# A maximum tile in the jobs' PSUM bank, and a job inside the step: a change to a decoder layer's order of work

## Chip, cores and metric

The kernel runs on one core of a Trainium2 chip. Times are device microseconds from launch to end. TensorE multiplies matrices into PSUM, a buffer of eight banks (numbered 0 to 7) of 512 floats a partition; VectorE, ScalarE and GpSimd do the rest, and SyncE, ScalarE and GpSimd issue DMAs. Each engine takes its instructions in the order in which they are written and waits on semaphores for the others.

## What is computed

One decoder layer on x (2 x 1024 x 512): self-attention with 16 query and 4 key heads of width 32, cross-attention over 2048 context rows under a mask, and a mixture of 8 experts of which each token takes one. Each stage is added to its input and normed:

```python
x = _layernorm(x + attn(x, ...))            # softmax(q k^T * 32**-0.5) v, then wo
x = _layernorm(x + xattn(x, ctx, mask, ...))  # masked scores are -1e9 (here -2**100 is added)
x = _layernorm(x + ffn(x, ...))             # gate * x @ expert_w[argmax] + expert_b
```

## The kernel before

**Units and steps.** The attention is cut into 32 units: a unit is one key head and 512 query rows with its four query heads. Units 0 to 15 are the self-attention, of 8 steps each (128 keys a step), units 16 to 31 the cross-attention, of 2 steps each: 160 steps in all (`NSTEP`), 128 of them self (`NSELF`). Q and K are split into a high and a low part, so that scores are exact enough in one pass.

**What a step does on TensorE** (lines 1150 to 1178). It makes four score tiles, one a head (`score_tile`, L975; in the cross part L979 and the mask through L981), into banks 0 to 2 in turn; ScalarE takes the exp of each (`exps`, L808), and a score tile waits for the exp three tiles earlier. It also makes four maximum tiles of a later unit (`max_tile`, L956; cross: L961 and L964 with the mask), 13 steps ahead in the self part and 3 in the cross part (`group_at`), into banks 3 and 4 in turn; VectorE reduces each to row maxima (`max_part`, L1237 or L1239), and a maximum tile waits until the tile before it in its bank is reduced. The order is written out by hand: a0 s0 a1 s1 s2 a2 s3 a3 (a for maxima, s for scores), then the jobs of `FILL[n, 0]`, the products of the step before (L997, bank 5), in odd steps the sums of exps of an earlier pair of steps (L1007, bank 6, after GpSimd added the pair's exps, L669), then the jobs of `FILL[n, 1]`.

**Jobs.** All other TensorE work is cut into jobs that a table (`fillers`) gives to steps, and all of them use bank 7 (`BANK_M`), one after the other: `job_at` waits until the job before is taken out of the bank (`mi_free`). Kinds: T transposes a unit's 16 columns of maxima (L1053); ScalarE copies the row out (`copied`, L771) and issues its DMA into row 96 of the unit's queries (`row_of_maxima`, L763), and the unit's first step waits for that DMA (`mrow`). Q, K and CK are projections (L1050, L1061): ScalarE takes the high part (`high`, L757, which waits until the buffer's earlier store has landed), VectorE the low part (`low`, L1254), SyncE stores both (L321, L327). CV are the cross values (L1065, `values`). WO and XWO are output projections (L1082): VectorE adds the residual and takes statistics (`summed`, L1280 to L1288); for every second one ScalarE takes a root (`spread`, L797, with a table load before and after it), VectorE its inverse (`inverse_spread`, L1295), GpSimd norms the rows (L651). TR and TR1 transpose normed rows (L1071, L1089), MT the cross mask, RO is the router (L1092).

**Order on the other engines.** ScalarE in step n: four exps, then (n below 64) the mask counts (`mask_sums`, L834), then its parts of the step's jobs. VectorE: four reductions, then the inverses of the step before, then its parts of the jobs, in one step of a unit the reciprocal of the denominators (L1415), in the cross part reciprocals (L1307). GpSimd: norms, the scaling of a finished unit (L663), in odd steps four pair sums (L669). SyncE: the load of a later unit's queries (L338, 768 KB, released by the last score of the unit before), the next mask load (L352, waits for the mask count of its step), the denominators' round trip through memory (L557, L560, L563, L568, in steps 2, 3, 5 and 6 of a unit), then the jobs' stores.

The step's order as written (L1165 and L1168 to L1170):

```python
for what, j in (("a", 0), ("s", 0), ("a", 1), ("s", 1), ("s", 2), ("a", 2), ("s", 3), ("a", 3)):
    ...
for job in FILL[n, 0]:
    job_at(job)
```

Of the kernel before, what the change touches and what calls it, by code (L numbers as in the profile page):

```python
# [19 lines left out]
T = B * S  # L20
# [18 lines left out]
NSELF = 128  # L39
NSTEP = 160  # L40
# [32 lines left out]
BANK_A = 3  # L73
BANK_O = 5
BANK_L = 6
BANK_M = 7
# [71 lines left out]


BLOCK_STEP = begin(23)  # L150

# [6 lines left out]
def decoder_layer(nc, x, xT, ctxT, mask, wqT, bq, wkT, bk, wvT, bv, woT, bo,  # L158
                  xwqT, xbq, xwkT, xbk, xwvT, xbv, xwoT, xbo, rw, rb, ew, eb, out):
    with ExitStack() as ctx:  # L160
# [581 lines left out]
        def _(act):  # L742
# [55 lines left out]

            def exps(n):
                for h in range(4):  # L800
# [16 lines left out]
            def sums_out(u):  # L817
                act.wait_ge(s["den"], begin(u + 1) // 2)
                if u == 0:
                    act.wait_ge(s["f_ebd"], 32)  # L820
                if u >= 2:
                    if u - 2 < 15:
                        act.wait_ge(s["dn_st"], 16 * (u - 1))
                    else:
                        act.wait_ge(s["att_ok"], u - 1)
                nc.scalar.activation(dn[:, u % 2, :], ps[:, BANK_L, :], ACT.Copy).then_inc(s["lev"], 1)

            def mask_sums(n):
# [52 lines left out]
            for n in range(NSTEP + 3):  # L881
# [13 lines left out]
                if n < NSTEP:  # L895
                    u, c = STEPS[n]
                    exps(n)
                    if n < 64:
                        mask_sums(n)
                for w in range(2):  # L900
                    for job in FILL[n, w]:
                        if job[0] in ("Q", "CK"):
                            high(job)
                        elif job[0] in ("T", "MT", "TR", "TR1"):
                            copied(job)
                        elif job[0] in ("WO", "XWO") and job[2] % 2:
                            spread(job)
                    if w == 0:
# [29 lines left out]
        def _(pe):  # L938
            mm = nc.tensor.matmul

            def max_tile(g, j):

                u, part, _ = group_unit(g)
                k, a = u % 4, 4 * g + j
                bank = BANK_A + a % 2
                n = 4 * part + j
                if n == 0:
                    pe.wait_ge(s[f"q_ld{u % 3}"], 16 * (u // 3 + 1))
                    pe.wait_ge(s[f"k_ld{k}"], 16 * (u // 8 + 1))
                    if u % 8 == 0 and u >= 16:  # L950
                        pe.wait_ge(s["m_eq"], 4 * (u // 8 - 1))
                if a >= 2:
                    pe.wait_ge(s["a_red"], a - 1)
                if u < 16:
# [56 lines left out]
            def job_at(job):  # L1011
# [5 lines left out]
                elif m < NL:  # L1017
                    pe.wait_ge(s["mi_free"], m)
                elif kind == "TR1" and job[2] >= 2:
                    pe.wait_ge(s["tr1_ok"], job[2] - 1)  # L1020
# [134 lines left out]
            for n in range(NSTEP + 3):  # L1155
                if n == BLOCK_STEP:
                    general()
                if n < NSTEP:
                    u, c = STEPS[n]
                    g = group_at(n)  # L1160
                    if c == 0:
                        pe.wait_ge(s["mrow"], 16 * (u + 1))
                        if u in (16, 24):
                            pe.wait_ge(s["mi_free"], JOB["MT", u // 8 - 2, 1, 1] + 1)
                    for what, j in (("a", 0), ("s", 0), ("a", 1), ("s", 1), ("s", 2), ("a", 2), ("s", 3), ("a", 3)):  # L1165
                        if what == "s":
                            score_tile(n, j)
                        elif g is not None:  # L1168
                            max_tile(g, j)
                for job in FILL[n, 0]:  # L1170
                    job_at(job)
                if 1 <= n <= NSTEP:
# [47 lines left out]
        def _(dve):  # L1220
# [8 lines left out]
            def max_part(g, j):  # L1229
# [4 lines left out]
                dve.wait_ge(s["a_mm"], a + 1)  # L1234
                bank = BANK_A + a % 2
                if u < 16:
# [60 lines left out]
            def logits(job):  # L1297
                _, t, i = job
                m = JOB[job]
                dve.wait_ge(s["mi_mm"], m + 1)  # L1300
                nc.vector.tensor_tensor(lg[:, 4 * t + i, :], ps[:, job_bank(m), 0:E], rb_s[:, :], ALU.add).then_inc(s["mi_free" if m < NL else "ro_ok"], 1)

            def inverse(u, part):
# [80 lines left out]
            for n in range(NSTEP + 3):  # L1384
# [12 lines left out]
                for w in range(2):  # L1397
                    for job in FILL[n - 1, w] if n else ():
                        if job[0] in ("WO", "XWO") and job[2] % 2:
                            inverse_spread(job)  # L1400
                for w in range(2):
                    for job in FILL[n, w]:
                        if job[0] in ("Q", "CK"):
                            low(job)
                        elif job[0] == "CV":
                            values(job)
                        elif job[0] in ("WO", "XWO"):
                            summed(job)
                        elif job[0] == "RO":
                            logits(job)  # L1410
                if 1 <= u <= 15 and c == 4:
# [128 lines left out]
```

## Time and profile before

| what | us |
|---|---|
| median of 3 runs (1390.58 to 1396.24) | 1394.45 |
| profiled execution | 1393.12 |
| its span, first to last instruction | 1391.0 |
| TensorE busy in it | 1156.1 |
| VectorE, ScalarE, GpSimd busy | 627.1, 557.4, 606.8 |

The mean granted TensorE clock was 0.908 of full speed. The self-attention runs from about 128 to 838 us of the span, the cross-attention from there to about 1200, the experts to the end. A wait is printed with the line that waited, the line that released it, microseconds in total, how often, and the longest. A tile on TensorE consists of a weight load (LDWEIGHTS, shown as PEld) and the matmul; as matmuls overlap, the busy time of one is longer than what it costs in the stream, and the chain of waits shows the latter.

### The profile page before, as it was taken

What the parts mean: (1) busy time and instruction counts of PE and PEld (TensorE: products, weight loads), DVE (VectorE), ACT (ScalarE), POOL (GpSimd) and SP (SyncE); (2) the same over time, 40 slices, a digit from 0 to 9 for tenths busy, and PEclk for the clock granted to TensorE, in tenths of its full rate; (3) what the DMA queues carried; (4) which work ended last, traced back from release to release, by engine and by line L of the source; (5) the groups of instructions that cost most, each with busy time, mean ns of one, the idle gap of its engine ahead of it and who ended that gap; (6) DMA issues with size and microseconds to landing.
All of it is one profiled execution on the core that took longest, in us unless ns stands there. A gap on an engine that the chain in (4) does not pass through costs nothing.

```text
span 1391.0 us, 15326 instructions
## 1 busy us (share of the span) xinstructions
PE 1156.1 (83%) x4977; PEld 545.4 (39%) x5000; DVE 627.1 (45%) x1092; ACT 557.4 (40%) x1161; POOL 606.8 (44%) x495
## 2 busy tenths in 40 slices
PE   5388999998999799987998887888668988771997
PEld 3244444443433334433643333443334444331443
DVE  0156666654455554444465203453435455232354
ACT  0002777765657344443245453342224344310211
POOL 3000666664537356242397364343225354545122
PEclk9777999999999899999999988899889999775899
DMA  8553333351443112343252232113443220105232
GB/s 304 174 171 104 113 116 115 115 157 62 139 153 94 62 46 61 107 133 103 62 156 68 66 89 66 45 46 97 132 138 100 67 54 17 45 0 213 96 110 69
DMA packets 85668, 141.49 MB, mean 102 GB/s; under 512 B 12147, under 2 KB 28147, under 8 KB 85579
## 3 DMA queue, kind: packets, MB, share of 16 engines
q1 hardware_dynamic: 74828, 116.93, 28.2%
q0 software_dynamic: 4544, 14.77, 2.8%
q10 hardware_dynamic: 6208, 8.72, 1.9%
q8 instruction: 44, 0.72, 0.2%
q14 instruction: 44, 0.35, 0.1%
HBM read 89.43 MB, written 51.74 MB: 101 GB/s over the span
## 4 chain that ended last, share of the span: by engine, by line
PE 62%; DMA 13%; DVE 7%; issue 5%; POOL 5%; ACT 4%; SPq 2%; POOLq 0%; ACTq 0%; DVEq 0%
PE ps L956 9%; PE ps L997 9%; PE ps L1082 8%; PE ps L1050 7%; PE ps L975 6%; PE ps L1211 5%; PE ps L1007 4%; DMA qst<-m_row 3%; PE ps L961 3%; DMA k_sc<-area 2%; POOL area L669 2%; DVE m_part L1237 2%; PE ps L979 2%; DMA qst<-q_sc 2%; PE ps L964 2%
## 5 line engine op out<-in xcount | busy, mean ns | idle before, releaser
L669 POOL TENSOR_TENSOR area<-area 128x512 f32<-128x512 f32 x320 | 398.0, 1274 | 367.7 <-PE ps L997 359.5
L808 ACT ACTIVATE area<-ps 128x512 f32<-128x512 f32 x640 | 340.6, 600 | 288.6 <-PE ps L975 157.5
L1237 DVE TENSOR_REDUCE m_part<-ps 128x1 f32<-128x512 f32 x512 | 330.3, 685 | 136.0 <-PE ps L956 135.4
L956 PE MATMUL ps<-kst,qst 96*128 96x512 f32 x512 | 254.1, 501 | 47.2 <-DVE m_part L1237 31.7
L975 PE MATMUL ps<-qst,kst 97*128 97x512 f32 x512 | 188.3, 411 | 25.9 <-ACT area L808 25.8
L956 PEld LDWEIGHTS ps<-kst,qst 96*128 96x128 f32 x512 | 99.4, 195 | 226.5 <-DVE m_part L1237 137.2
L997 PE MATMUL ps<-area,vall 128*32 128x512 f32 x1280 | 177.8, 629 | 0.2 <-issue 0.2
L1239 DVE TENSOR_REDUCE m_part<-ps 128x2 f32<-128x512 f32 x128 | 86.3, 683 | 110.2 <-PE ps L964 70.7
L961 PE MATMUL ps<-kst,qst 96*128 96x256 f32 x256 | 82.1, 407 | 56.9 <-DMA qst<-m_row 23.9
L975 PEld LDWEIGHTS ps<-qst,kst 97*128 97x128 f32 x512 | 98.1, 193 | 57.5 <-ACT area L808 35.6
L663 POOL TENSOR_TENSOR atta<-atta,dn 128x512 f32<-128x512 f32 x17 | 21.6, 1268 | 209.8 <-DVE dn L1307 209.8
L1050 PE MATMUL ps<-xty,area 128*128 128x512 f32 x160 | 77.4, 629 | 14.7 <-DMA xty<-xT_dram 11.0
L1007 PE MATMUL ps<-area,ones 128*32 128x512 f32 x640 | 89.1, 630 | 0.0
L979 PE MATMUL ps<-qst,kst 97*128 97x512 f32 x128 | 83.2, 682 | 5.3 <-ACT area L808 5.3
L961 PEld LDWEIGHTS ps<-kst,qst 96*128 96x128 f32 x256 | 54.4, 224 | 83.2 <-DMA qst<-m_row 29.7
L1211 PE MATMUL ps<-area,atta 128*128 x160 | 73.9, 605 | 0.1
L1082 PE MATMUL ps<-atta 128*128 128x512 f32 x128 | 62.9, 642 | 8.9 <-POOL atta L663 6.8
L1082 PE MATMUL ps<-area,atta 128*128 128x512 f32 x128 | 63.2, 640 | 3.5 <-ACT m_row L771 3.5
L834 ACT ACTIVATE pc<-area,minus 128x256 bf16<-128x256 int32 x128 | 64.7, 522 | 1.2 <-DMA area<-mask_dram 1.2
L1050 PE MATMUL ps<-xty,atta 128*128 128x512 f32 x128 | 60.9, 620 | 3.6 <-DVE area L1254 3.0
L1307 DVE RECIPROCAL dn<-dn 128x128 f32<-128x128 f32 x68 | 59.0, 913 | 0.0
L737 POOL DMA_INDIRECT out_dram<-vall,atta x20 | 19.7, 985 | 82.1 <-DVE vall L1494 82.1
(153 smaller groups left out, 1091.5 us busy)
## 6 DMA issues: line engine op xcount, KB each, us to landing
q_sc<-area SPq DMA_DIRECT2D x96, 256.0 KB
qst<-q_sc SPq DMA_DIRECT2D x32, 768.0 KB, 6.0
area<-mask_dram SPq DMA_DIRECT2D x64, 256.0 KB, 3.7
xs_sc<-pc POOLq DMA_DIRECT2D x8, 774.0 KB, 13.3
atta<-xs_sc SPq DMA_DIRECT2D x20, 258.0 KB, 2.7
xres<-x_dram SPq DMA_DIRECT2D x16, 256.0 KB, 4.6
x_sc<-xres SPq DMA_DIRECT2D x16, 256.0 KB, 2.0
xres<-x_sc SPq DMA_DIRECT2D x16, 256.0 KB, 2.7
```

Source lines behind the costliest of these rows:

```text
L669: nc.gpsimd.tensor_tensor(probs[slot(2 * q)][:, h, :], probs[slot(2 * q)][:, h, :], probs[1][:, h, :], ALU.add).then_inc(s["dadd"], 1)
L808: nc.scalar.activation(probs[slot(n)][:, h, :], ps[:, (4 * n + h) % 3, :], ACT.Exp, scale=SCALE).then_inc(s["exp"], 1)
L956: last = mm(ps[:, bank, :], qst[0:R, u % 3, h, i * P:(i + 1) * P], kst[0:R, k * S + half * 512:k * S + half * 512 + 512], start=True, stop ...
L961: mm(ps[:, bank, i * GK:(i + 1) * GK], qst[0:R, u % 3, h, (2 * f + i) * P:(2 * f + i + 1) * P], kst[0:R, k * S + h * GK:k * S + (h + 1) * ...
L975: mm(ps[:, bank, :], kst[0:R + 1, k * S + c * P:k * S + (c + 1) * P], qst[0:R + 1, u % 3, h, :], start=True, stop=True)\
L979: mm(ps[:, bank, :], kst[0:R + 1, col:col + P], qst[0:R + 1, u % 3, h, :], start=True, stop=True)
L997: last = mm(ps[h * DH:(h + 1) * DH, BANK_O, :], v, probs[slot(n)][:, h, :], start=(c == 0), stop=(c == chunks(u) - 1), skip_group_check=True)
L1007: last = mm(ps[h * DH:(h + 1) * DH, BANK_L, :], ones[:, 0:DH], probs[slot(2 * q)][:, h, :], start=(c == 0), stop=(c == chunks(u) - 2), ski ...
L1050: last = mm(ps[:, bank, :], w[:, k, c0:c0 + P], xt[t][:, k, :], start=(k == 0), stop=(k == KC - 1))
L1082: last = mm(ps[:, bank, :], att[:, (u0 + k) % 8, i * P:(i + 1) * P], (wo if kind == "WO" else wq)[:, k, :], start=(k == 0), stop=(k == KC ...
L1211: mm(ps[:, n % 4, :], xsT[:, n % 2, k, :], area[:, ds(expert * (KC * D) + k * D, D)], start=(k == 0), stop=True, skip_group_check=True)
L1237: nc.vector.reduce_max(m_part[:, n // 2, n % 2:n % 2 + 1], ps[:, bank, :], AX.X).then_inc(s["a_red"], 1)
```

## The change

Two things. First, in a self step n that has no job, and after a step without a job at its very end (`third_bank`), the third maximum tile goes into bank 7, and the fourth into the bank of the first (banks 3, 4, 7, 3, otherwise 3, 4, 3, 4). `bank_users` walks through all tiles and jobs in order and notes for each tile its bank and the tile before it there, for each job the last tile in bank 7, and for each tile in bank 7 how many jobs must be done. The waits follow these tables. Second, the first job of `FILL[n, 0]` (`middle(n)`) is issued between s2 and a2, on ScalarE between the third and the fourth exp (the mask counts come after), and on VectorE between the second and third reduction, with the inverses of the step before ahead of it. Further jobs of the step stay where they were. SyncE's and GpSimd's programs are unchanged.

By the tables, 51 steps have a third tile in bank 7 (29 even, 22 odd, all within steps 2 to 126) and 81 steps have a job in the middle: in the self part 16 T, 12 TR, 9 WO, 9 Q, 5 MT, 3 CK, 3 CV, in the cross part 15 T and 9 others.

```diff
+def third_bank(n):
+    return n < NSELF and not any(FILL[m, w] for m, w in ((n, 0), (n, 1), (n - 1, 1)) if m >= 0)
+
+def middle(n):
+    return FILL[n, 0][0] if n < NSTEP and FILL[n, 0] else None
+
+def bank_users():
+    bank, prev, job_after, jobs_done, last = {}, {}, {}, {}, {}
+    done = NF
+    def tile(a, b):
+        bank[a], prev[a] = b, last.get(b)
+        last[b] = a
...
+        for j in range(4) if g is not None else ():
+            if j == 2 and third_bank(n):
+                tile(4 * g + j, BANK_M)
+                jobs_done[4 * g + j] = done
+            else:
+                tile(4 * g + j, BANK_A + (0, 1, 0, 0 if third_bank(n) else 1)[j])
+        for w in range(2):
+            for job in FILL[n, w]:
+                job_after[job] = last.get(BANK_M)
+                done += 1
+    return bank, prev, job_after, jobs_done
+MAX_BANK, MAX_PREV, JOB_AFTER, JOBS_DONE = bank_users()
...
@@ ScalarE @@
-                    exps(n)
+                    exps(n, range(3))
+                    if middle(n):
+                        job_out(middle(n))
+                    exps(n, (3,))
                     if n < 64:
                         mask_sums(n)
...
+                        if job != middle(n):
+                            job_out(job)
...
@@ TensorE, max_tile (and the same bank in max_part) @@
-                bank = BANK_A + a % 2
+                bank = MAX_BANK[a]
...
-                if a >= 2:
-                    pe.wait_ge(s["a_red"], a - 1)
+                if MAX_PREV[a] is not None:
+                    pe.wait_ge(s["a_red"], MAX_PREV[a] + 1)
+                if a in JOBS_DONE:
+                    pe.wait_ge(s["mi_free"], JOBS_DONE[a])
...
@@ TensorE, job_at @@
                     pe.wait_ge(s["mi_free"], m)
+                    if JOB_AFTER.get(job) is not None:
+                        pe.wait_ge(s["a_red"], JOB_AFTER[job] + 1)
...
-                    for what, j in (("a", 0), ("s", 0), ("a", 1), ("s", 1), ("s", 2), ("a", 2), ("s", 3), ("a", 3)):
+                    for what, j in (("a", 0), ("s", 0), ("a", 1), ("s", 1), ("s", 2), ("j", 0), ("a", 2), ("s", 3), ("a", 3)):
...
                 for job in FILL[n, 0]:
-                    job_at(job)
+                    if job != middle(n):
+                        job_at(job)
...
@@ VectorE @@
+            def inverse_spreads(n):
+                for w in range(2):
+                    for job in FILL[n, w] if n >= 0 else ():
+                        if job[0] in ("WO", "XWO") and job[2] % 2:
+                            inverse_spread(job)
...
-                for j in range(4) if g is not None else ():
-                    max_part(g, j)
+                for j in range(4):
+                    if j == 2 and middle(n):
+                        inverse_spreads(n - 1)
+                        job_out(middle(n))
+                    if g is not None:
+                        max_part(g, j)
```

## Rows read from the trace of the kernel before

**Rows 1.** The page, part 4: the chain that ended last, by engine.

```profile
PE 62%; DMA 13%; DVE 7%; issue 5%; POOL 5%; ACT 4%; SPq 2%; POOLq 0%; ACTq 0%; DVEq 0%
```

**Rows 2.** The waits of TensorE: waiting line, releasing line; us in total, times, longest.

```profile
PE ps L956 <- DVE m_part L1237: 31.7, 38, 5.1
PE ps L975 <- ACT area L808: 25.8, 18, 7.1
PE ps L961 <- DMA qst<-m_row: 23.9, 8, 4.9
...
PE ps L1082 <- ACT m_row L771: 5.0, 7, 1.7
...
PE ps L1050 <- ACT m_row L771: 3.2, 4, 1.4
```

**Rows 3.** The chain, 205 to 216 us: start, us, what (a1, a2, a3, products, T).

```profile
207.28 0.23 PE ps L956
...
207.99 0.35 PE ps L956
...
208.57 0.36 PE ps L956
208.94 1.00 PE ps L997 x8
...
212.30 0.11 PE ps L1053
```

**Rows 4.** Timeline, 200 to 216 us: start, busy us, engine, line, shape [idle].

```profile
207.09 2.58 DVE L1237 TENSOR_REDUCE m_part<-ps 128x1 f32<-128x512 f32 x4 [1.59 <-PE ps L956]
...
209.86 0.50 PE L956 MATMUL ps<-kst,qst 96*128 96x512 f32 x1
```

**Rows 5.** The chain of the whole span: GpSimd's first of many pieces, 704 to 731.

```profile
704.82 2.00 POOL area L669 x2
```

**Rows 6.** The timeline, 300 to 345 us: two steps with output projections.

```profile
319.98 0.69 DVE L1280 TENSOR_TENSOR xres<-ps,xres 128x512 f32<-128x512 f32 x1 [2.52 <-PE ps L1082]
...
322.07 1.28 ACT L808 ACT_TABLE_LOAD   x1
...
326.58 5.11 PE L1082 MATMUL ps<-area,atta 128*128 128x512 f32 x8 [1.72 <-ACT m_row L771]
```

**Rows 7.** The timeline, 200 to 216 us: the step after a projection.

```profile
201.55 0.69 ACT L757 ACTIVATE area<-ps,bq_s 128x512 fp32r<-128x512 f32 x1 [2.75 <-PE ps L1050]
...
202.27 0.75 DVE L1254 SCALAR_TENSOR_TENSOR area<-ps,bq_s,area 128x512 fp32r<-128x512 f32 x1 [4.66 <-ACT area L757]
...
203.67 0.50 PE L956 MATMUL ps<-kst,qst 96*128 96x512 f32 x1 [0.98 <-DVE m_part L1237]
```

**Rows 8.** The chain, 380 to 425 us: a projection, and a round trip's store.

```profile
386.36 3.44 PE ps L1050 x8
...
396.66 9.09 DMA rec_sc<-rcomp
```

**Rows 9.** The timeline, 838 to 886 us; last, L763's landings after 838 us.

```profile
862.10 1.09 ACT L808 ACTIVATE area<-ps 128x512 f32<-128x512 f32 x2 [0.34 <-PE ps L981]
...
863.56 0.32 SPq L338 DMA_DIRECT2D qst<-q_sc  x1
...
864.40 0.51 ACTq L763 DMA_DIRECT2D qst<-m_row  x1
...
870.16 0.79 PE L961 MATMUL ps<-kst,qst 96*128 96x256 f32 x2 [4.24 <-DMA qst<-m_row]
...
DMA to landing us min/median/max: 1.8/5.1/6.7
```

**Rows 10.** Windows: stretch, length, PE, PEld, DVE, ACT, POOL busy, clock, DMA, GB/s.

```profile
870.16:875.16 5.00, 5.00 (x14) 2.99 (x16) 1.38 (x2) 1.40 (x3) 0.01 (x1) 0.50 0.26 95
```

**Rows 11.** The waits of ScalarE, as in rows 2.

```profile
ACT area L757 <- DMA q_sc<-area: 23.3, 5, 7.0
...
ACT area L757 <- DMA xk_sc<-area: 9.8, 2, 5.7
```

More of the change, by code:

```diff
@@ L147, in job_bank @@
     return {"XWO": (0, 1, 2, 3), "TR1": (4, 7, 4, 7), "RO": (5, 6, 5, 6)}[kind][i]
+def third_bank(n):
[8 more added lines that the diff above has]
+        last[b] = a
+    for g in range(13):
+        for j in range(4):
+            tile(4 * g + j, BANK_A + j % 2)
+    for n in range(NSTEP):
+        g = group_at(n)
+        for j in range(4) if g is not None else ():
[10 more added lines that the diff above has]
+MAX_BANK, MAX_PREV, JOB_AFTER, JOBS_DONE = bank_users()
 BLOCK_STEP = begin(23)
@@ L797, in spread, with exps @@
                 nc.scalar.activation(sd[:, r % 4 - 1:r % 4 + 1], mv[:, r % 4 - 1:r % 4 + 1, 1], ACT.Sqrt, bias=eps_s[:, 0:1]).then_inc(s["o_sd"], 1)
-            def exps(n):
-                for h in range(4):
+            def exps(n, heads):
+                for h in heads:
                     act.wait_ge(s["sc"], 4 * n + h + 1)
@@ L826, in sums_out, with job_out @@
                 nc.scalar.activation(dn[:, u % 2, :], ps[:, BANK_L, :], ACT.Copy).then_inc(s["lev"], 1)
+            def job_out(job):
+                if job[0] in ("Q", "CK"):
+                    high(job)
+                elif job[0] in ("T", "MT", "TR", "TR1"):
+                    copied(job)
+                elif job[0] in ("WO", "XWO") and job[2] % 2:
+                    spread(job)
             def mask_sums(n):
@@ L901, in _ @@
                     for job in FILL[n, w]:
[L902 to L907, printed above, removed]
+                        if job != middle(n):
+                            job_out(job)
                     if w == 0:
@@ L1164, in _ @@
                             pe.wait_ge(s["mi_free"], JOB["MT", u // 8 - 2, 1, 1] + 1)
-                    for what, j in (("a", 0), ("s", 0), ("a", 1), ("s", 1), ("s", 2), ("a", 2), ("s", 3), ("a", 3)):
+                    for what, j in (("a", 0), ("s", 0), ("a", 1), ("s", 1), ("s", 2), ("j", 0), ("a", 2), ("s", 3), ("a", 3)):
                         if what == "s":
                             score_tile(n, j)
+                        elif what == "j":
+                            if middle(n):
+                                job_at(middle(n))
                         elif g is not None:
@@ L1234, in max_part @@
                 dve.wait_ge(s["a_mm"], a + 1)
-                bank = BANK_A + a % 2
+                bank = MAX_BANK[a]
                 if u < 16:
@@ L1301, in logits, with job_out @@
                 nc.vector.tensor_tensor(lg[:, 4 * t + i, :], ps[:, job_bank(m), 0:E], rb_s[:, :], ALU.add).then_inc(s["mi_free" if m < NL else "ro_ok"], 1)
+            def job_out(job):
+                if job[0] in ("Q", "CK"):
+                    low(job)
+                elif job[0] == "CV":
+                    values(job)
+                elif job[0] in ("WO", "XWO"):
+                    summed(job)
+                elif job[0] == "RO":
+                    logits(job)
+            def inverse_spreads(n):
[3 more added lines that the diff above has]
+                            inverse_spread(job)
             def inverse(u, part):
@@ L1388, in _ @@
                 g = group_at(n) if n < NSTEP else None
-                for j in range(4) if g is not None else ():
-                    max_part(g, j)
+                for j in range(4):
+                    if j == 2 and middle(n):
[3 more added lines that the diff above has]
+                        max_part(g, j)
                 if n == 65:
@@ L1396, in _ @@
                         dve.sem_inc(s["tbl_ok"], 1)
[L1397 to L1400, printed above, removed]
+                if not middle(n):
+                    inverse_spreads(n - 1)
                 for w in range(2):
                     for job in FILL[n, w]:
[L1403 to L1410, printed above, removed]
+                        if job != middle(n):
+                            job_out(job)
                 if 1 <= u <= 15 and c == 4:
```

## The prediction

> **What bounds the kernel now.** I read the page first, then the waits of TensorE, then the chain through single steps. The chain that ended last is 62% TensorE, 13% DMA, 7% VectorE and 5% "issue" [rows 1]: TensorE sets the pace, and what can be won is time in which it stands. The waits say where it stands [rows 2]: 31.7 us for VectorE's row maxima, 25.8 us for ScalarE's exps, 23.9 us in eight places for the DMA of a row of maxima, 8.2 us for ScalarE's copy of that row out of the jobs' bank before another job may start (5.0 + 3.2). I call a step's maximum tiles a0 to a3, their reductions r0 to r3, its score tiles s0 to s3. In a plain step of the self-attention a tile costs TensorE 0.23 us; a2 takes 0.35 and a3 0.36, as each finds its bank just being emptied [rows 3]. A wait there costs 0.12 or 0.13 us, and 0.25 us a step.
>
> **Third tile in the jobs' bank.** By the job table 51 self steps qualify, 29 even and 22 odd. a2 goes to bank 7 and waits for nothing; a3 goes to a0's bank, and r0 is done by then. In exchange the next step's a0 now waits for r3 of this step, no longer for r2. In an even step no sums stand in between: the four reductions start at 207.09 and end at 209.67, and the next a0 starts at 209.86 [rows 4]. With some 0.04 us from engine to engine (0.03 between ScalarE's end and VectorE's start in [rows 7]) it could start at 209.71, so 0.15 us is won, not 0.25. An odd step has the sums of a pair of steps in between as well and keeps 0.25. 29 x 0.15 + 22 x 0.25 = 9.9 us. Five of the steps lie near 700 to 731 us, where GpSimd's work carries the chain [rows 5]; I take 1 us off: **8.9**. Bounds: 0 (another engine is late at once) and 12.8 (51 x 0.25).
>
> **The transpose T alone in the middle** (7 self steps). T needs 0.11 us [rows 3], and what it waits for, the final reduction of the step before, ends soon after r3 of that step. Behind it a2 and a3 find their banks free: 0.25 a step and some of T's own time, 0.28 x 7 = **2.0**. ScalarE now copies the row and issues its DMA between the third and the fourth exp, 0.51 us for the issue alone [rows 9], so the fourth exp is that much later; TensorE wants it for s2 of the next step, over 2 us away. Bounds 0 and 2.8.
>
> **T with another job behind it** (seven self steps with maxima, some steps without and some of the cross part). The second job needs T copied out: 8.2 us of waits [rows 2]. In the row at 326.58 the copy stood behind four exps and the mask counting [rows 6]. It now stands behind three exps and ends about when a3 does; I leave 0.2 us in each of the 11 places and count 6.0, and 7 x 0.25 for the steps: **7.8**. Bounds 2 and 10.2.
>
> **Another job in the middle** (34 self steps with maxima). Before, TensorE waited at a2 and a3 and then did the job; now the job fills the waiting. 13 odd steps win 0.25: 3.3. Four follow a step that ended on a projection, where a2 waited 0.98 us because VectorE's subtraction came before r0 [rows 7]; the job covers it: 3.9. Even steps lose something: after a projection ends, ScalarE's high part (0.69 us) and VectorE's low part (0.75) come before r2, so r2 ends 2.14 us after the job, while TensorE is at the next a0 after three tiles and the products, 3 x 0.24 + 1.00 = 1.72 [rows 3]. A stall of 0.46 with its semaphore, less the 0.25 won: -0.21 x 9 = -1.9, the two value jobs of this kind among them. Six transposes of normed rows in even steps: + 0.9. Six output projections in even steps carry a square root with two table loads, which now stand before the fourth exp and no longer before the next step's first. VectorE's sum, statistics and ScalarE's root need some 3.5 us from 319.98 to the end of the reload at 323.35 [rows 6]. The job ends 0.9 us earlier and the fourth exp takes 0.55, so TensorE comes past s3 of the next step some 0.4 us sooner where no mask is counted (four steps, + 1.6), and at about the same time where it is (two). Sum **7.8**; bounds -11 (each of the 22 long jobs stalls the next step by 0.5) and 15.
>
> **What the order costs.** Up to step 63, ScalarE counts the mask after its exps, and SyncE's next mask load waits for that count; all that SyncE does later in the step stands behind it. A long job in the middle pushes s3, the fourth exp and the count back by about the job, 3.44 us [rows 8] and 0.69 for its high part. In steps 50 to 53 this delays the denominators' round trip, of which one piece, the reciprocals' store behind a mask load, took 9.09 us to land [rows 8]; its end holds GpSimd, the exps and TensorE, the 7.1 us in [rows 2]. I count 4 us for it and 1 for the unit before. The cross-key jobs, paced by SyncE's stores, and the region where GpSimd carries the chain [rows 5] take 1 each: **-7**. Bounds 0 and -22.
>
> **The row of maxima before a cross unit.** A cross unit has two steps, and T stands in the step before the unit that needs its row. At 863.56 SyncE issues a load of 768 KB, released by s3; at 864.40 ScalarE issues the row; TensorE goes on at 870.16 after 4.24 us [rows 9]. In the new order T follows s2. The copy then waits for the third exp alone, which ends at 863.19 (862.10 + 1.09), so the row is issued near 863.5, 0.9 us earlier and level with the load. If it lands as long after its issue as now, 0.9 is won; the shortest landing of any such row is 1.8 us, the median 5.1 [rows 9]. Between them I take 3.75, the middle, for two ties: 2.85 each, 5.7. I estimate the other five from the same three ends (third exp, s3, load): 3.5 where T ran at the low clock and the row gets well ahead, 1.3 for two places where the exps lag and the row stays behind, 2.3 for two that wait little. Sum **12.8**, of 23.9. Bounds: -1 (the row falls behind the load, which itself comes T's 0.11 us later) and 34. The upper end holds the clock too: it was granted at 0.50 for the 5 us after 870.16 [rows 10], so work of 2.5 us took 5; I suppose the same for four of the eight places, 10 us, and have none of it in the 12.8.
>
> Here a rule bears on the row's race. The Trainium skill, "DMA: Bandwidth & Descriptors", section "Queues, rings and completion order", says that each DMA engine takes turns between the queues that have work, packet by packet, so a row from ScalarE's queue should not stand behind all of SyncE's load. The trace has 5.72 us for this row in the chain against 1.8 for the shortest, so before the change it does not bear that out; the rival "row overtakes" gives the time by it.
>
> **Sum.** 8.9 + 2.0 + 7.8 + 7.8 - 7 + 12.8 = 32.3 us. The profiled execution took 1393.12 us (span 1391.0 and 2.1 around it), the median is 1394.45, 1.3 more. 1393.1 - 32.3 + 1.3 = **1362 us**. General code, the expert stage and everything from 1200 us on are untouched.
>
> **Rivals.** *The row overtakes the load.* If it lands in 2 to 3 us, nearly all of 23.9 us goes, say 22, and the clock stays up, 10: 32 in place of 12.8, so 1343. For it: its landing alone; against it: 5 us today with a lead of only 0.84 for the load. *The gains are pinned.* SyncE's store chains, the denominators' round trips and GpSimd decide when TensorE goes on, and what is won between them is given back: the -7 becomes -22 and the row wins 6: 26.5 - 22 + 6 = 10.5 in all, 1384. For it: the chain runs 13% through DMA; against: unit after unit it runs through TensorE alone. *ScalarE blocks.* A job's part on ScalarE that waits now holds the fourth exp of its own step. ScalarE waited 23.3 us for projection stores and 9.8 us for cross-key stores [rows 11], mostly unseen by TensorE; if these 33 us and 8 us of table loads (six roots of 1.28 us [rows 6]) reach it, 41 - 32.3 = 9 is lost: 1403. It decides once the fourth exp ends later than 2.6 us after the job, when TensorE, the 1.72 us and four tiles on, stands at s2 of the next step. Against it: the waits fall at the end of the same store as before, and TensorE then has nearly as much other work. The Trainium skill, "TensorE: Matmul & The Clock Gate", section "Architectural detail", calls ScalarE and VectorE strict FIFO; by that rule this blocking is what the new order invites, and the trace agrees: the exps of the step at 322.07 stand behind the root's reload of 1.28 us [rows 6]. *It does not do what it says:* a2 could still wait, for the last job in the bank; by the table no job stands in that step, so this is left to the bounds.
>
> **How the numbers follow.** Forecast 0.57 (1349 to 1374), overtakes 0.13, pinned 0.20 (1375 to 1392), blocked 0.10. The range 1340 to 1388 leaves out the blocked case, a fourth of the pinned one and some of the first rival, just under 0.2. This kernel can be told from no change at 0.5%, 7 us: faster holds the forecast, the overtaking and over half of the pinned case, 0.82; same 0.10; slower 0.08.
>
> **What would show it.** Right: a plain odd step with a2 and a3 at 0.24 in the chain, an even one near 3.16 us; the row's issue before or level with the 768 KB load, and waits for it under 2 us; next to no waits for the row's copy. Wrong: waits of a0 for r2 or r3 that grow past 10 us in sum, exps that wait for stores with TensorE behind them, the round trip near 396 later by more than 4 us, or waits for the row still at 4 us.

## The result, and the profile after

| | before | after |
|---|---|---|
| median, us | 1393.86 | 1335.99 |
| all runs, us | 1390.58 to 1396.24 (4) | 1329.75 to 1337.52 (4) |
| profiled execution / its span, us | 1393.12 / 1391.0 | 1335.59 / 1333.5 |
| mean granted clock of TensorE | 0.908 | 0.905 |

The ratio is 0.9586, with a 95% interval of 0.9557 to 0.9615: 57.9 us faster. The forecast was 32.3 us, and the range ended at 1340, 4 us above the measured time. The direction was right, and the gain nearly twice the forecast.

The changed program has its lines moved: maxima tiles of the self part are now L1004, of the cross part L1009; scores L1023 and L1027; T is L1103, its copy L810, the row's DMA L802, and SyncE's query load L377.

The chain of the page, part 4 of the kernel after, answers [rows 1]. TensorE still carries it, and the shares are nearly the same. By line they are not: the page before has "DMA qst<-m_row", the row of maxima, with 3% of the span on the chain, and the page after no longer lists it; in its place "DMA q_sc<-area", a projection's store, comes in with 3%:

```profile
PE 61%; DMA 12%; DVE 8%; POOL 6%; issue 5%; ACT 3%; SPq 3%; POOLq 0%; DVEq 0%; ACTq 0%
```

The waits of TensorE in the kernel after (waiting line, releasing line; us in total, times, longest) answer [rows 2]:

```profile
PE ps L1004 <- DVE m_part L1291: 34.8, 38, 5.7
...
PE ps L1023 <- ACT area L847: 19.7, 12, 8.7
...
PE ps L1009 <- DMA qst<-q_sc: 11.3, 3, 5.1
...
PE ps L1009 <- DMA qst<-m_row: 4.9, 2, 4.1
...
PE ps L1132 <- ACT m_row L810: 1.0, 3, 0.6
```

The wait for the row of maxima fell from 23.9 us in eight places to 4.9 in two. That is one execution. In another of the same kernel, run later (the changed kernel beside the one with the load held, below), it was 9.3 in three: unit 25's row went out 0.02 us behind its load there, and 0.60 us ahead of it here.

```profile
PE ps L1009 <- DMA qst<-m_row: 9.3, 3, 4.5
```

The waits for its copy, 5.0 and 3.2 us before, are 1.0 and 0.3 here. The wait for VectorE is no shorter (34.8 for 31.7): the list has 38 waits as before, 0.9 us each on average; the many of 0.12 us that the third bank took away [rows 3] are too short for it. One wait grew, that for the 768 KB of queries: 6.6 us in two places before, 11.3 in three after.

The self steps: the chain of the kernel after in an even step, from a0 to the next a0 (start us, us, what), answers [rows 3]:

```profile
204.96 0.43 PE ps L1004
205.38 0.24 PE ps L1023
205.62 0.24 PE ps L1004
205.86 0.47 PE ps L1023 x2
206.33 0.24 PE ps L1004
206.57 0.24 PE ps L1023
206.81 0.24 PE ps L1004
207.04 0.99 PE ps L1045 x8
208.04 0.01 issue
208.05 0.47 PE ps L1004
...
209.47 0.11 PE ps L1103
209.58 0.29 PE ps L1004
209.87 0.24 PE ps L1023
210.11 0.36 PE ps L1004
```

a2 and a3 take 0.24 us each where they took 0.35 and 0.36. The next a0 stands right behind the products: the step is 3.09 us long, while the prediction had said "near 3.16". The last four lines are the step after it, with T in the middle: there a2 takes 0.29 and a3 still 0.36.

The cross steps: the timeline of the kernel after around the transpose for unit 17 (start, busy us, engine, line, shape [idle]) answers [rows 9]:

```profile
838.71 1.09 ACT L847 ACTIVATE area<-ps 128x512 f32<-128x512 f32 x2 [0.34 <-PE ps L1029]
...
838.98 0.27 PE L1103 MATMUL ps<-ident,m_fin 128*16 128x128 f32 x1
...
839.69 0.25 ACT L810 ACTIVATE m_row<-ps 16x128 fp32r<-16x128 f32 x1
...
839.81 0.39 PE L1029 MATMUL ps<-area,identb 128*128 128x512 bf16 x1
...
839.97 0.51 ACTq L802 DMA_DIRECT2D qst<-m_row  x1
840.28 0.32 SPq L377 DMA_DIRECT2D qst<-q_sc  x1
...
842.46 0.51 PE L1009 MATMUL ps<-kst,qst 96*128 96x256 f32 x2
```

And the landings of the 16 rows of the cross units (L802 from 815 us on):

```profile
L802 ACTq DMA_DIRECT2D qst<-m_row x16: 510/516/556, 823.9 to 1124.1; - x16
...
DMA to landing us min/median/max: 1.8/1.8/6.1
```

T now stands ahead of the step's last score (the 0.39 at 839.81). The row goes out at 839.97, and the load at 840.28, behind the last score. TensorE goes on at 842.46 without the wait of 4.24 us that it had there before [rows 9]. Over the 16 rows the median landing fell from 5.1 to 1.8 us.

Where the 57.5 us between the two spans lie, by the first exp of a step: 21.1 before step 127 (the self part, with 2.0 us that this execution lost ahead of the first step), 33.5 from there to the first exp of step 157, and 3 behind it. Below, "the cross part" runs to the last exp of step 159, and "the self part" up to step 127: by that the cross part took 356.9 us before and 326.2 after, 30.7 less, and 329.2 in the other execution.

### The profile page after: what moved, and what is told of

The parts are those of the page before. It is cut to its first block, busy times and chain, and to the rows that moved or that the text cites. A ratio compares the mean times of both kernels' runs of the same rounds, so it can differ in the third digit from the quotient of the medians.

```text
span 1333.5 us, 15435 instructions
## 1 busy us (share of the span) xinstructions
PE 1131.2 (85%) x4976; PEld 544.1 (41%) x5000; DVE 620.0 (46%) x1092; ACT 557.6 (42%) x1161; POOL 607.2 (46%) x495
## 4 chain that ended last, share of the span: by engine, by line
PE 61%; DMA 12%; DVE 8%; POOL 6%; issue 5%; ACT 3%; SPq 3%; POOLq 0%; DVEq 0%; ACTq 0%
PE ps L1045 9%; PE ps L1004 9%; PE ps L1132 7%; PE ps L1100 7%; PE ps L1023 7%; PE ps L1265 5%; PE ps L1055 4%; POOL area L708 3%; DMA k_sc<-area 3%; DMA q_sc<-area 3%; DVE m_part L1291 2%; PE ps L1009 2%; DMA qst<-q_sc 2%; SPq L366 2%; PE ps L1027 1%
## 5 line engine op out<-in xcount | busy, mean ns | idle before, releaser
L847 ACT ACTIVATE area<-ps 128x512 f32<-128x512 f32 x640 | 346.2, 599 | 278.8 <-PE ps L1023 150.5
L1291 DVE TENSOR_REDUCE m_part<-ps 128x1 f32<-128x512 f32 x512 | 325.5, 683 | 118.9 <-PE ps L1004 117.8
L1004 PE MATMUL ps<-kst,qst 96*128 96x512 f32 x512 | 250.1, 494 | 50.2 <-DVE m_part L1291 34.8
L1023 PE MATMUL ps<-qst,kst 97*128 97x512 f32 x512 | 192.9, 419 | 19.7 <-ACT area L847 19.7
L1004 PEld LDWEIGHTS ps<-kst,qst 96*128 96x128 f32 x512 | 100.9, 198 | 195.4 <-DVE m_part L1291 109.3
L1023 PEld LDWEIGHTS ps<-qst,kst 97*128 97x128 f32 x512 | 99.5, 196 | 63.2 <-ACT area L847 36.8
L1009 PE MATMUL ps<-kst,qst 96*128 96x256 f32 x256 | 77.6, 387 | 38.5 <-issue 14.2
L1027 PE MATMUL ps<-qst,kst 97*128 97x512 f32 x128 | 79.4, 652 | 5.2 <-ACT area L847 5.2
L1009 PEld LDWEIGHTS ps<-kst,qst 96*128 96x128 f32 x256 | 50.3, 212 | 68.0 <-issue 30.4
L776 POOL DMA_INDIRECT out_dram<-vall,atta x20 | 19.7, 984 | 81.3 <-DVE vall L1560 81.3
```

The lines of the kernel that those rows point to most:

```text
L1004: last = mm(ps[:, bank, :], qst[0:R, u % 3, h, i * P:(i + 1) * P], kst[0:R, k * S + half * 512:k * S + half * 512 + 512], start=True, stop ...
L1009: mm(ps[:, bank, i * GK:(i + 1) * GK], qst[0:R, u % 3, h, (2 * f + i) * P:(2 * f + i + 1) * P], kst[0:R, k * S + h * GK:k * S + (h + 1) * ...
L1023: mm(ps[:, bank, :], kst[0:R + 1, k * S + c * P:k * S + (c + 1) * P], qst[0:R + 1, u % 3, h, :], start=True, stop=True)\
L1027: mm(ps[:, bank, :], kst[0:R + 1, col:col + P], qst[0:R + 1, u % 3, h, :], start=True, stop=True)
L1291: nc.vector.reduce_max(m_part[:, n // 2, n % 2:n % 2 + 1], ps[:, bank, :], AX.X).then_inc(s["a_red"], 1)
```

## The experiments

Two theories. *Theory R*: the row's place decides. A row that reaches its queue ahead of the 768 KB load lands in 1.8 us and one behind it in 5 to 6, so the cross term was worth about 30 us and not 12.8. *Rival E*: the gain comes from work now lying under the fourth score on TensorE, T the earliest of it, and the row is only along for the ride. All times below are medians, ratios are against the kernel before on the same chip; what is said of parts and waits is from the trace of one execution each.

### The third bank alone

```
 def middle(n):
-    return FILL[n, 0][0] if n < NSTEP and FILL[n, 0] else None
+    return None
```

> The third bank without any job moved (the jobs stay behind the step's scores). Theory R (the row's place: what the prediction under-priced is the cross row term; the row of maxima now reaches its queue ahead of SyncE's 768 KB query load, and its landing no longer holds TensorE) expects only the third-bank term of the prediction, about -9 us, 1385 us, all of it on the self steps and none behind step 127. The rival E (all steps gain because TensorE is held less by VectorE, and the row only follows) expects more, -15 or beyond, with part of it on the cross steps.

Measured 1380.17 us, ratio 0.9906 (0.9868 to 0.9944), 14 us faster by the medians: nearer to E's 15 than to R's 9, and so no help in choosing. In its trace 8.9 us are won before step 127, and the cross part takes 353.0 us where it took 356.9; R had expected nothing there. The waits for the row are whole (24.8 us in eight places), and the program of the cross steps is the old one, so these 3.9 us are not the row's; TensorE is busy 6.2 us less there with as many matmuls, which is clock. The third bank is not what took the row's waits away. Its 51 steps win 10.9 us, more than the 8.9 predicted, which is taken up below.

### The middle job alone

```
 def third_bank(n):
-    return n < NSELF and not any(FILL[m, w] for m, w in ((n, 0), (n, 1), (n - 1, 1)) if m >= 0)
+    return False
```

> Jobs moved between the third and fourth scores, maxima tiles on their two banks as before. Both theories expect the cross gain whole, about -32 us behind step 127. For the self steps the prediction's terms (-2.0, -7.8, -7.8, +7) give -10.6, so 1336 + 9 = about 1345 us in all. If the third bank and the middle job need each other, it is slower than 1350.

Measured 1345.81 us, ratio 0.9647 (0.9594 to 0.9700), 49 us faster. The cross part takes 331.0 us, 25.9 less than before and not the 32 expected, with 9.1 us of waits for the row left, and the self part 18.1 less. The two parts don't need each other: 14 + 49 = 63, for 57.9 together.

### T of the cross units alone

```
 def middle(n):
-    return FILL[n, 0][0] if n < NSTEP and FILL[n, 0] else None
+    return FILL[n, 0][0] if NSELF - 1 <= n < NSTEP and FILL[n, 0] and FILL[n, 0][0][0] == "T" else None
```
(and third_bank false, as above)

> Only the transposes T of the cross units sit in the middle (16 or so steps); nothing else of the change. Theory R expects the whole cross gain, -30 to -34 us, about 1362 us, with L802's wait by TensorE down from 24 us to about 5. If the prediction's sizing (row landing in the middle between early and late) were right after all, -13 us, 1381 us, and the rest of the gain would come from the other jobs of the cross steps.

Measured 1366.31 us, ratio 0.9790 (0.9742 to 0.9839), 28 us faster from 16 moved transposes. Waits for the row: 9.7 us in three places, where Theory R had expected 5; unit 25's row went out 0.03 us behind its load. This is near Theory R's number (30 to 34), but E could also live with it, since T was moved. The next two runs part them.

### The old order, with the load held until the row has landed

```
             def load_queries(v):
                 ...
+                if v >= 18:
+                    sp.wait_ge(s["mrow"], 16 * (v - 1))
                 sp.dma_start(qst[0:R, v % 3, ...
```

> The kernel before, with one wait added on SyncE: the 768 KB query load of a cross unit is issued only when the row of maxima that is just due has landed. T and all else stay in their old place. Theory R expects the row to land within 1.8 to 2.5 us of its issue instead of 5 to 6, and TensorE's 24 us of waits for it to fall to a few: -15 to -28 us (1366 to 1379 us), although T isn't moved at all. Rival E (T's earlier time is the gain, and the load is no matter) expects no change, or slower by what the later load costs: 1394 to 1405 us.

Measured 1366.73 us, ratio 0.9781 (0.9731 to 0.9830): 28 us faster, with every instruction of TensorE, ScalarE and VectorE in its old order. The timeline of this kernel at the same place as above, then its landings from 815 us on, then its waits of TensorE for the whole span:

```profile
860.43 0.27 PE L1055 MATMUL ps<-ident,m_fin 128*16 128x128 f32 x1
...
861.04 0.51 ACTq L765 DMA_DIRECT2D qst<-m_row  x1
...
862.86 0.50 PE L963 MATMUL ps<-kst,qst 96*128 96x256 f32 x2 [0.30 <-DMA qst<-m_row]
862.89 0.32 SPq L340 DMA_DIRECT2D qst<-q_sc  x1
```

```profile
DMA to landing us min/median/max: 1.8/1.8/4.4
```

```profile
PE ps L963 <- DMA qst<-q_sc: 10.7, 6, 3.7
...
PE ps L963 <- DMA qst<-m_row: 4.9, 6, 2.9
```

The row goes out at 861.04, lands 1.8 us later, and TensorE has lost 0.30 us instead of 4.24. The load, 1.85 us behind the row, costs 4.1 us more waiting in the whole kernel (10.7 for 6.6). Rival E expected nothing here. It falls: the row's landing is the gain, whoever lets it go first. (One row, unit 22's, needs 4.4 us here too, with the load held behind it; its delay is not this load's.)

### The new order, with the row late again

```
                     exps(n, range(3))
-                    if middle(n):
+                    if n < NSELF - 1 and middle(n):
                         job_out(middle(n))
                     exps(n, (3,))
+                    if n >= NSELF - 1 and middle(n):
+                        job_out(middle(n))
```

> The changed kernel, but on the cross steps ScalarE copies the middle job's result only after all four exponentials, so that the row of maxima is issued behind SyncE's query load again; TensorE's part of the job stays in the middle. Theory R (the row's place in the queues) expects the waits of L1009 for the row back at about 20 us and 20 to 28 us of the gain lost: 1356 to 1364 us. Rival E (the gain comes from T and the other jobs lying under the fourth score on TensorE) expects at most the 0.6 us of one exponential on 16 or so rows: 1336 to 1346 us.

Measured 1360.47 us, ratio 0.9755 (0.9708 to 0.9803): 24 of the changed kernel's 57.9 us are lost by ScalarE's one exp ahead of the row. In its timeline the load goes out at 838.49 and the row at 839.22; then its landings from 815 us on, and the row's line among the waits of TensorE:

```profile
838.49 0.32 SPq L377 DMA_DIRECT2D qst<-q_sc  x1
...
839.22 0.52 ACTq L802 DMA_DIRECT2D qst<-m_row  x1
```

```profile
DMA to landing us min/median/max: 1.8/5.3/7.5
```

```profile
PE ps L1011 <- DMA qst<-m_row: 24.3, 8, 5.3
```

TensorE still has T and the other jobs in the middle, and it helps it nothing: the cross part takes 355.8 us, as before the change. ScalarE's parts of four other jobs moved with T's copies, and the jobs behind T wait longer for the copy: 4.5 us in all, where it was 1.3 in the kernel after, a small part of the 24. These two runs show Theory R from both sides, the row early with T late, and the row late with T early.

### The new order on the self steps alone

```
 def middle(n):
-    return FILL[n, 0][0] if n < NSTEP and FILL[n, 0] else None
+    return FILL[n, 0][0] if n < NSELF - 1 and FILL[n, 0] else None
```

> The changed kernel, with the jobs moved on the self steps alone; from step 127 on they lie behind the scores, as before. Theory R, with the cross gain a thing of its own (28 us from moving T alone on the cross steps), expects the changed kernel's self gain by its trace, 21 us, perhaps up to 30 by subtraction of the medians (57.9 - 28): 1364 to 1373 us. The waits of L1009 for the row are whole again, about 24 us. If the parts depend on each other, it is outside of that.

Measured 1358.43 us, ratio 0.9768 (0.9717 to 0.9820): 34 us, above the 21 to 30 expected. In its trace the self part ends 28.0 us earlier; 9 us more are won in the cross part, whose program is the old one (347.7 us for 356.9) and whose row waits are whole (23.4). Most of these 9 us are clock: over the cross part TensorE is busy 7.7 us less than in the kernel before with as many matmuls, and 6.0 of it lies in the seven steps shown in the next section. What sets the clock there, beside the waits, stays open. Put beside the changed kernel's 1335.99, the jobs of the cross steps are worth 22 us when the self part is already done.

### Where the clock comes back

The stretch from the first exp of step 127 to that of step 134 (the rows of the first four cross units fall into it) in one row for each kernel: stretch, length, busy time and count of PE, PEld, DVE, ACT and POOL, granted clock, DMA share, GB/s. In this order: before; the old order with the load held; after; after with the row late; the new order on the self steps alone:

```profile
843.01:923.73 80.72, 64.66 (x263) 31.30 (x266) 32.13 (x53) 26.37 (x44) 21.49 (x18) 0.83 0.23 58
```

```profile
846.37:909.39 63.02, 56.81 (x263) 26.82 (x266) 32.37 (x53) 26.01 (x44) 21.63 (x18) 0.95 0.29 74
```

```profile
821.91:884.18 62.27, 54.78 (x263) 26.49 (x266) 31.92 (x53) 25.81 (x45) 21.59 (x18) 0.97 0.30 75
```

```profile
817.87:894.62 76.75, 59.83 (x263) 28.91 (x266) 31.91 (x53) 26.03 (x45) 21.49 (x18) 0.89 0.24 61
```

```profile
814.96:891.23 76.27, 58.62 (x263) 28.38 (x266) 32.11 (x53) 26.14 (x44) 21.52 (x18) 0.91 0.24 61
```

The same 263 matmuls keep TensorE busy for 64.66 us before and 54.78 after. So of the 18.5 us won here, 9.9 are the same work at a higher clock, and 8.7 are the waits for the row (12.8 us in this stretch before, 4.1 after). The kernel with the load held has both as well; the two with the row late have the waits back whole, and about half of the clock. Over all kernels of this study the busy time of this stretch was 58.6 to 64.7 us in the four with late rows and 53.3 to 56.8 us in the nine traces with early ones, 2 to 11 us apart. In each of the four, TensorE waited three times for a row, 3.6 to 5.3 us each, and each time the granted clock then fell to the lower of its two levels (0.50, 1.2 GHz). In all, the lower level was granted for 27.3 us of the stretch before, 23.9 with the third bank alone, 17.1 with the row late and 13.7 on the self steps alone. The kernel after had 3.4 us of it, behind the one row wait that it kept, and the old order with the load held 6.8. So in this stretch the lower clock came with the row waits; why it stayed longer behind some than behind others, the traces don't say.

That is this stretch alone. Over the whole cross part the picture is less clear. For each kernel, the sum of three windows and TensorE's busy time in it, in this order: before; the third bank alone; the self steps alone; after with the row late (these four with late rows); the old order with the load held; after; after, another execution:

```profile
sum 356.86, PE 285.70; mean PE 95.23
```

```profile
sum 353.00, PE 279.48; mean PE 93.16
```

```profile
sum 347.70, PE 277.99; mean PE 92.66
```

```profile
sum 355.80, PE 284.88; mean PE 94.96
```

```profile
sum 336.23, PE 283.96; mean PE 94.66
```

```profile
sum 326.19, PE 276.23; mean PE 92.08
```

```profile
sum 329.15, PE 275.67; mean PE 91.89
```

The first three have one and the same cross program and late rows, and yet differ by 7.7 us. With the load held, TensorE is busy only 1.7 us less than before: what that execution won in the first units it lost behind them. Between after with the row late and the kernel after, whose TensorE program is the same, it is 8.7 us, and 9.2 in the other execution. So the clock's part in the row's gain lies anywhere from 2 to 9 us over the cross part, and one execution differs from another by nearly as much.

### Nine jobs put back behind the scores

```
 def middle(n):
-    return FILL[n, 0][0] if n < NSTEP and FILL[n, 0] else None
+    return FILL[n, 0][0] if n < NSTEP and FILL[n, 0] and n not in (42, 44, 50, 52, 53, 82, 84, 89, 90) else None
```

> The changed kernel, but nine jobs go back behind the scores: the ones whose step came out longer in the changed kernel's trace than before (steps 42, 44, 50, 52, 53, 82, 84, 89 and 90: WO, Q and CK). If those losses belong to these jobs' place, their sum, 0.57 + 0.54 + 0.37 + 0.28 + 1.06 + 0.36 + 0.29 + 2.29 + 1.68 = 7.4 us, comes back: 1329 us. If each is the other end of a neighbour's gain (0.71 before the 0.57, 1.41 after the 0.37), about nothing comes back, or some is lost: 1334 to 1340 us.

Measured 1333.25 us, ratio 0.9557 (0.9516 to 0.9598): 2.7 us under the changed kernel, not to be told from it. The trace wins 27.3 us before step 127, and those of the changed kernel 21.1 in one execution and 25.4 in a second (below). In this trace the nine steps have their old lengths again, 7.4 us in all, but nine steps beside them (43, 54, 56, 57, 85, 88, 91 to 93) are 6.3 us longer: the losses were mostly the other end of a neighbour's gain. Whether anything is left over, this run can't say.

### The changed kernel with the load held, twice

The wait of the fourth experiment, added to the changed kernel; a second time beside the changed kernel itself; and with the nine jobs put back as well.

```
             def load_queries(v):
                 ...
+                if v >= 18:
+                    sp.wait_ge(s["mrow"], 16 * (v - 1))
```

> The changed kernel, with SyncE's query load of a cross unit held until the row that is just due has landed. Theory R expects only what row waits are left to go: 4.9 us, 4.1 of them at T16, so 1331 to 1334 us; against it the load is issued some 2 us later, and TensorE already waits 8.7 us for it (two waits, near 936 us), which may grow by 2 each: 1336 in the worst case. A theory that the gain of the row-first wait in the old kernel (28 us) is a second, separate gain would expect it on top: about 1310 us.

> The changed kernel itself beside the next one, on the same chip: 1336 us, 0.956 to 0.962 of the kernel before.

> The changed kernel with SyncE's query load held until the due row has landed, once more, in more rounds beside the changed kernel. By the trace of the first such run, T16's steps give 5.4 us and nothing is lost behind them, so 1330 us; 4.2 us more stood on self steps whose program is the same, and these are expected not to repeat. If they do repeat, 1325 us.

> The two edits before this one together, for a kernel faster than the changed one. If both give what they were worked out to (7.4 and 3 to 4 us): 1325 us. If neither: 1336 us.

Measured 1324.86 us, ratio 0.9498 (0.9453 to 0.9543); then 1335.98, ratio 0.9591 (0.9552 to 0.9630), for the changed kernel and 1326.51, 0.9536 (0.9498 to 0.9574), with the load held; with the nine jobs put back too, 1321.32, 0.9481 (0.9446 to 0.9516). Side by side the wait is worth 9.5 us, more than the expected 3 to 6. By the traces of that pair 2.7 us lie before step 127, where the programs are the same, 4.7 at unit 16's row, the one that in the trace of after was still behind its load (issued 0.16 us after it, landing in 6.1 us), and 3.5 behind that, up to step 157. The 28 us of the wait in the old order don't come on top, so they were the same gain. The last kernel has the lowest time of all, but its interval overlaps those of the kernel that only adds the wait, so which of the two is better isn't settled. Both are faster than the kernel after.

## Why the prediction was off, step by step

**What bounds it:** right. TensorE carried the chain, and what was won was its waiting, above all for one DMA.

**The cross row, 12.8 us: the step that failed.** The runs put this term at 22 to 28 us (medians of the fifth, sixth, third and fourth experiment). Two things in it were wrong: it had nothing for the clock, and it priced a place in a race by a mean.

"I suppose the same for four of the eight places, 10 us, and have none of it in the 12.8" put the clock at nothing in the sum, though [rows 10] showed 0.50 right behind a wait of 4.24 us, and gave no reason. Between before and after, TensorE's busy time over the cross part fell by 9.5 us, and by 10.0 in the other execution; 1.7 to 9.2 of it goes with the row alone, by the pairs of kernels above that have the same TensorE program.

"Between them I take 3.75, the middle, for two ties" priced a row that leaves level with the load at the mean of landing early and landing late. The rows are not spread about a mean. In the kernel before, the twelve rows with a load beside them were issued 0.5 to 1.3 us behind it and landed in 4.4 to 6.7 us. In the kernel after, seven of the nine that were issued 0.3 us or more ahead of it landed within 2.7 us, the other two in 4.4 and 3.7; the two that led by 0.17 and 0.15 took 5.2 and 5.6. The packets of the traces show where the line runs: a row's first packet starts 1.18 us after its issue if nothing is ahead of it, a load's first mostly 0.97 us after. So a row should need a lead of some 0.21 us, an estimate from these two. All ten rows with leads of 0.15 to 0.17 us, in the five traces of kernels with T in the middle and no load held, landed late (4.5 to 5.6 us); of the 37 that led by 0.31 or more, unit 22's left out, every one moved before the load, and 33 landed within 2.7 us (the others in 3.2 to 3.8).

I had the row "level"; it was 0.31 us ahead [rows 9, its answer above]. It went out 0.17 us after the end of the third exp, where I had taken 0.3, and the load 0.48 us after, where it had been 0.37: T's 0.11, which I had in the bound and not in the tie. By units, with the waits that are gone in the two executions of the kernel after (which unit stands for which words of the prediction is read from the waits and the clock in the trace of before):

| part of the term | predicted | after | after, another execution |
|---|---|---|---|
| two ties (units 17 and 18) | 5.7 | 7.9 | 7.9 |
| T at the low clock (22) | 3.5 | 3.2 | 3.0 |
| row stays behind (16 and 25) | 1.3 | 4.8 | 0.6 |
| little wait (28 to 30) | 2.3 | 3.0 | 3.0 |
| sum | 12.8 | 19.0 | 14.6 |

So the ties cost the forecast 2.2 us, and unit 25 is a toss: its row leads by 0.60 us in one execution and is 0.02 behind in the other. Against the waits won stand 4.7 and 4.3 us more waiting for the load, which the term didn't have either; 3.5 us less waiting for VectorE's maxima in the cross steps (11.5 before, 8.0 after) came on top. As waits alone the term was not far off; by these traces the larger part of what it lacked is the clock.

**The rivals.** *The row overtakes the load* gave 1343, nearest to the measured 1336, with a chance of 0.13 and a price of 32 (22 of waits and 10 of clock), above the 22 to 28 of the medians. That it came nearest is luck in part, for its mechanism is not what happened: a row that is behind does not overtake. The Trainium skill, "DMA: Bandwidth & Descriptors", section "Queues, rings and completion order", has each DMA engine take turns between its queues by packets; by that alone, a row 0.73 us behind the load should not stand behind all of it. The traces disagree: the rows of the fifth experiment with a load 0.4 to 0.73 us ahead landed in 4.6 to 7.5 us, one of the kernel after, 0.31 us ahead of its load, in 1.78. In the kernel before, the first packet of each of the twelve late rows started only when 312 or more packets of 2 KB on SyncE's queue had started since the load's issue, of which the load has 384, and eleven of the twelve rows landed 0.2 to 1.9 us after their load. *The gains are pinned* and *ScalarE blocks* did not come: ScalarE's waits for projection stores are 26.6 us (23.3 in [rows 11]), and TensorE's waits for the exps fell from 25.8 to 19.7, though these stores now stand on the chain with 3%. The round trip whose store took 9.09 us [rows 8] has one of 6.48 us after.

**The self terms: 19.5 predicted, 21 to 28 measured** before step 127, in six executions of kernels with this self part. Summed over the steps of each kind in the trace after (3.2 us more lie in steps of none of these kinds):

| term | predicted | measured |
|---|---|---|
| third tile, 51 steps | 8.9 | 11.3 |
| T alone, 7 steps | 2.0 | 0.8 |
| T with a job behind | 7.8 (11 places) | 7.0 (8 self steps) |
| another job, less the order's cost | 7.8 - 7 | 1.0 |

The third tile was under-sized in the even steps. I kept the four reductions at 2.58 us [rows 4] and let the next a0 wait for their end. But that length held VectorE's own waiting for a2 and a3; with these earlier the reductions take 2.48 (the row below, from the timeline of after, 200 to 212 us), and the next a0 stands right behind the products. Plain even and odd steps win 0.22 and 0.23 us, and 29 x 0.22 + 22 x 0.23 is 11.4. T alone was oversized: 0.11 us a step. Behind T a3 does not find its bank free, it takes 0.36 as before, and T's 0.11 stays on the path (the last four lines of the chain above). The job and order terms hold as a sum alone, which is luck: steps 52 and 53 lose 1.3, and the cross-key steps 89 to 91 a net 2.7 us of which the steps to 94 win back 1.9, where I had 4 + 1 + 1 + 1.

```profile
205.42 2.48 DVE L1291 TENSOR_REDUCE m_part<-ps 128x1 f32<-128x512 f32 x4 [1.59 <-PE ps L1004]
```

**What would show it:** "the row's issue before or level with the load, and waits for it under 2 us; next to no waits for the row's copy" was what came for the places that won, and the term behind it had been priced at about half of its worth. The one sign of the wrong kind was "waits of a0 for r2 or r3 that grow past 10 us": that list moved by 3 us alone.

## What to carry to other kernels

When a small DMA that an engine waits for goes out beside a large one, price it as early or late by whose packets start first, and not at the mean: work out both issue times to a tenth of a microsecond, with what the moved instruction itself pushes back and the time from issue to first packet of each (1.18 and 0.97 us here). If the lead is thin, hold the large one until the small one has landed: one wait on SyncE gave 28 us here without moving any work. Where a wait on TensorE is followed by a stretch at the low clock, as in [rows 10], put the clock's part into the term too, as a range: 2 to 11 us in the first four cross units here, beside 9 us of waits, and 2 to 9 over the whole cross part. And read such a part from more than one execution.

## What the runs showed of the hardware

An 8 KB row on ScalarE's queue mostly lands 1.8 to 2.7 us after its issue when a 768 KB load on SyncE's queue follows 0.3 us or more behind it (seven of nine in the kernel after), and in 4.4 to 7.5 us when the load is 0.4 us or more ahead. The load itself takes as long in either order (median 5.7 us before, 6.0 after). Near the middle it is not a mean: leads of 0.15 to 0.17 us landed late, ten of ten; the row's first packet starts 1.18 us after its issue, the load's mostly 0.97. A late row waits for more than a share of the load: in the kernel before, eleven of twelve landed 0.2 to 1.9 us after the load itself.

The clock over the first four cross units was 0.83 in the kernel before, 0.89 and 0.91 in two kernels with late rows, 0.95 to 1.00 where the rows were early, and the same matmuls were busy for 64.7 down to 53.3 us. Each row wait of 3.6 us or more there was followed by a stretch at the lower level. The 0.91 came with whole row waits (23.4 us): the lower level was then granted for 13.7 us and not for 27.3, and no run here settled why.
